# Early x loads from ScalarE's queue, and another order of the first steps on VectorE, in a cross-attention and feed-forward kernel

### What does this kernel compute?

```python
# x (32, 56, 512), ctx (32, 1500, 512); all float32
Q = layernorm(x) @ Wq.T + bq
K = ctx @ Wk.T + bk
x = x + softmax(Q @ K.T / sqrt(512)) @ ctx
x = x + (layernorm(x) @ sign) * softplus(scale)
```

### Which lines change?

The loads of x for steps 1 and 2 are issued by ScalarE, not SyncE. VectorE turns the second third of six pieces before the query bias and adds the first queries afterwards in a row. The statistics of step 1's x come among the last thirds; all of step 2's x comes before the keys of step 1, and the statistics of step 3's x after the softmax bias of step 1. The copies of the first queries go by the piece that needs them, and TensorE waits for two copies a piece instead of eight for four. The softmax bias takes one VectorE operation, not two.

```diff
@@ first_q_spread (ScalarE)
-                for s in (1, 3):
-                    for i in range(QUADS):
-                        f = (i + s) % QUADS
+                for f in range(QUADS):
+                    for s in (1, 3):
+                        i = (f - s) % QUADS
@@ SyncE
-            sp.wait_ge(xn_ready, 1)
-            load_x(1, x_norm, x_norm_loaded)
...
-                if p < 3:
+                if p in (1, 2):
                     next_x(2 * p + 2)
@@ ScalarE, setup
             nc.scalar.activation(unused[:], gabs[:], ACT.Exp, scale=-1.0)
+            act.wait_ge(xn_ready, 1)
+            load_x(act, 1, x_norm, x_norm_loaded)
             x_copy(0, bank_a)
@@ ScalarE, step
                 if is_first(p):
                     x_copy(p + 1, bank_a)
+                    act.wait_ge(xn_ready, 2)
+                    load_x(act, 2, x_norm, x_norm_loaded)
@@ softmax_bias (VectorE)
-                nc.vector.tensor_tensor(cmax[0:R, :], smax[0:R, :], crow[p % RING][0:R, :], ALU.add).then_inc(cmax_ready, 1)
-                dve.wait_ge(cmax_ready, p + 1)
-                nc.vector.tensor_tensor(ebias[0:R, :], crow[p % RING][0:R, :], cmax[0:R, :],
-                                        ALU.subtract).then_inc(ebias_ready, 1)
+                nc.vector.scalar_tensor_tensor(out=ebias[0:R, :], in0=smax[0:R, :], scalar=crow[p % RING][0:R, :],
+                                               in1=crow[p % RING][0:R, :], op0=ALU.add, op1=ALU.subtract,
+                                               reverse1=True).then_inc(ebias_ready, 1)
@@ VectorE, setup
+            dve.wait_ge(first_loaded[1], 32)
+            for j in range(EARLY):
+                turn_thirds(1, 1, j, turned_parts)
             dve.wait_ge(qbias_full, 1)
...
-            dve.wait_ge(first_loaded[1], 32)
-            for j in range(EARLY):
-                turn_thirds(1, 1, j, turned_parts)
-                if j % 2 == 1:
-                    first_q_add(j // 2)
+            for yc in range(C - 1):
+                first_q_add(yc)
             dve.wait_ge(first_loaded[2], 32)
             for j in range(EARLY):
                 turn_thirds(2, 1, j, turned_ready)
                 if j == 1:
-                    for yc in range(EARLY // 2, C):
-                        first_q_add(yc)
+                    first_q_add(C - 1)
             for j in range(EARLY, SLOTS):
+                if j == EARLY + 1:
+                    x_stats(1)
+                    dve.wait_ge(xstat_ready, 2)
                 turn_thirds(1, 2, j, turned_ready)
-            x_stats(1)
-            dve.wait_ge(xstat_ready, 2)
-            turn(0, 0, 0, SLOTS)
-            x_aggregate(1)
-            for j in range(SLOTS + 1, J):
+                if j == EARLY + 1:
+                    x_aggregate(1)
+            for j in range(SLOTS, J):
                 turn(0, 0, 0, j)
@@ VectorE, step
-                    if ahead:
+                    if ahead and p > 1:
                         x_stats(ahead[0])
...
                 softmax_bias(p, par)
-                if ahead and not first:
+                if p == 1:
+                    x_stats(3)
+                    dve.wait_ge(xstat_ready, 4)
+                    x_aggregate(3)
+                elif ahead and not first:
                     x_normalise(ahead[0])
...
                 if first:
...
+                    x_stats(2)
+                    dve.wait_ge(xstat_ready, 3)
+                    x_aggregate(2)
...
                     q_add(q_count(p), bank_c, p + 1, 1, 0, C)
+                    if p == 1:
+                        x_normalise(3)
...
                 row_sums(p)
                 if first:
-                    turns(*nxt, (0, 1, 2, 3))
-                elif not last:
+                    x_normalise(2)
+                    x_turn(2)
+                    c_column(2, p)
+                    turns(*nxt, (0, 1))
+                if not last:
                     turns(*nxt, (2, 3))
@@ score (TensorE)
                 for j in range(J):
+                    if is_first(p):
+                        pe.wait_ge(first_q_spread_act, 2 * j + 2)
                     if is_first(p) and j % QUADS == 0:
-                        pe.wait_ge(first_q_spread_act, 8 * (j // QUADS) + 8)
                         pe.wait_ge(first_q_spread_dve, 2 * (j // QUADS) + 2)
```

More of the change, by code:

```diff
@@ L100, in xattn_ffn_kernel @@
         smax = sb("smax", [128, 1])
-        cmax = sb("cmax", [128, 1])
         ebias = sb("ebias", [128, 1])
@@ L195, in xattn_ffn_kernel @@
         smax_ready = sem("smax_ready")
-        cmax_ready = sem("cmax_ready")
         ebias_ready = sem("ebias_ready")
@@ L252, in x_of, with load_x @@
             return ([2], [3, 4], [5, 6])[p] if p < 3 else [p + 4] if p < STEPS - 4 else []
+        def load_x(queue, p, dst, loaded):
+            src = x_v[bass.ds(p, 1)].rearrange("n b t d -> (n b) t d")
+            for b in range(2):
+                queue.dma_start(dst[b * HALF:b * HALF + T, :], src[b]).then_inc(loaded, 16)
         @block.sync
@@ L266, in load_keys @@
                         sp.dma_start(dst, src).then_inc(loaded or keys_loaded[par], 16)
[L268 to L271, removed]
             def store(p):
@@ L281, in _ @@
             sp.wait_ge(x_zeroed, 2)
-            load_x(0, x_norm, x_norm_loaded)
+            load_x(sp, 0, x_norm, x_norm_loaded)
             for g in range(GROUPS):
                 load_keys(0, 0, g, loaded=first_loaded[g])
-            load_x(0, x_res, x_res_loaded)
+            load_x(sp, 0, x_res, x_res_loaded)
             for c in range(C):
                 sp.dma_start(signs[c][:, :], sign[c * 128:(c + 1) * 128, :]).then_inc(sign_loaded, 16)
-            sp.wait_ge(xn_ready, 1)
-            load_x(1, x_norm, x_norm_loaded)
             sp.wait_ge(setup_mm, C)
@@ L297, in next_x @@
                 sp.wait_ge(xn_ready, u)
-                load_x(u, x_norm, x_norm_loaded)
+                load_x(sp, u, x_norm, x_norm_loaded)
             def step(p, par, half):
@@ L302, in step @@
                     sp.wait_ge(x1_ready, p)
-                    load_x(p, x_res, x_res_loaded)
-                if p < 3:
+                    load_x(sp, p, x_res, x_res_loaded)
+                if p in (1, 2):
                     next_x(2 * p + 2)
@@ L747, in step @@
                 if first:
-                    turns(*nxt, (0, 1, 2, 3))
-                elif not last:
+                    x_normalise(2)
[3 more added lines that the diff above has]
+                if not last:
                     turns(*nxt, (2, 3))
[L751 to L754, removed]
+                if len(ahead) > 1:
+                    x_stats(ahead[1])
+                    dve.wait_ge(xstat_ready, ahead[1] + 1)
                 if not last:
                     turns(*nxt, (4,))
-                if x_late:
-                    x_aggregate(x_late)
                 if len(ahead) > 1:
+                    x_aggregate(ahead[1])
                     c_column(ahead[0], p)
@@ L762, in step @@
                     turns(*nxt, (5, 6))
-                if x_late:
-                    x_normalise(x_late)
-                    x_turn(x_late)
+                if len(ahead) > 1:
+                    x_normalise(ahead[1])
+                    x_turn(ahead[1])
                 if not last:
                     turns(*nxt, (7,))
-                if ahead:
+                if ahead and not first:
                     c_column(ahead[-1], p)
```

### Where does the old version spend its time?

The page is one execution under the profiler, slowest core; times in us unless marked ns, Lnnn a source line. Parts: engine busy times, 40 slices in busy tenths (PEclk is TensorE's granted clock), DMA queues, the critical chain, the costliest instruction groups (busy, mean ns, idle before and its releaser), DMA issues.

```text
span 494.2 us, 13365 instructions
## 1 busy us (share of the span) xinstructions
PE 484.1 (98%) x5690; PEld 275.4 (56%) x5690; DVE 387.6 (78%) x624; ACT 303.4 (61%) x796; POOL 32.1 (7%) x92
## 2 busy tenths in 40 slices
PE   7999999999999999999999999999999999999997
PEld 4565464574736556473645647474655647364545
DVE  2798989879888969888896978888797777778623
ACT  3295668556684966667595766668486626456420
POOL 1100010101001010000101000000100000000000
PEclk9999999999999999999999999999999999999999
DMA  8996855918567391937649193855819284680000
GB/s 280 419 378 277 326 234 188 383 45 336 213 246 324 131 417 61 377 155 295 273 154 409 53 411 131 319 230 202 367 53 423 94 341 190 255 294 20 21 19 19
DMA packets 22336, 115.65 MB, mean 234 GB/s; under 512 B 3481, under 2 KB 3705, under 8 KB 9993
## 3 DMA queue, kind: packets, MB, share of 16 engines
q1 hardware_dynamic: 21776, 114.75, 59.8%
q10 hardware_dynamic: 502, 0.06, 0.1%
HBM read 111.13 MB, written 3.67 MB: 232 GB/s over the span
## 4 chain that ended last, share of the span: by engine, by line
PE 81%; DMA 8%; DVE 6%; ACT 2%; SPq 1%; issue 1%; DVEq 0%
PE attended L847 31%; PE scores L872 28%; PE bank_c L811 8%; DMA keys<-in_ctx 5%; DVE turned L505 3%; PE scores L832 2%; PE bank_a L882 2%; PE bank_a L881 2%; PE bank_a L885 2%; PE scores L902 2%; DMA x_norm<-in_x 2%; DMA keys<-in_L_xattn_Wq 2%; ACT probs L419 1%; DVE gmax L586 1%; PE bank_b L832 1%
## 5 line engine op out<-in xcount | busy, mean ns | idle before, releaser
L505 DVE STREAM_TRANSPOSE turned<-keys 128x768 f32<-128x768 f32 x244 | 219.4, 947 | 3.3 <-DMA keys<-in_ctx 2.3
L872 PE MATMUL scores<-turned,qT 32*56 32x384 f32 (+1 forms) x3072 | 171.0, 478 | 0.8 <-DVE turned L505 0.7
L847 PE MATMUL attended<-keys,probsT 125*56 125x512 f32 x768 | 168.2, 594 | 0.9 <-ACT probsT L378 0.9
L872 PE MATMUL scores<-turned,queries_of 32*56 32x384 f32 (+1 forms) x1024 | 162.2, 478 | 0.0
L378 ACT ACTIVATE probs<-probs 32x128 f32<-32x128 f32 (+1 forms) x240 | 72.1, 300 | 75.5 <-DVE probs L626 70.0
L872 PEld LDWEIGHTS scores<-turned,qT 32*56 32x56 f32 x3072 | 90.2, 124 | 50.3 <-issue 20.6
L847 PEld LDWEIGHTS attended<-keys,probsT 125*56 125x56 f32 x768 | 52.5, 130 | 104.4 <-issue 102.8
L378 ACT ACTIVATE qT<-queries_of 32x448 f32<-32x448 f32 (+2 forms) x182 | 95.6, 525 | 8.5 <-DVE queries_of L578 2.3
L872 PEld LDWEIGHTS scores<-turned,queries_of 32*56 32x56 f32 x1024 | 63.0, 124 | 26.3 <-issue 18.2
L419 ACT ACTIVATE probs<-scores,ebias 120x512 f32<-120x512 f32 x48 | 32.5, 685 | 52.1 <-DVE ebias L593 52.1
L378 ACT ACTIVATE xnT<-xn_turned 32x128 f32<-32x128 f32 (+1 forms) x192 | 56.4, 294 | 8.1 <-DVE xn_turned L548 3.6
(11 more groups left out here) (120 smaller groups left out, 339.7 us busy)
## 6 DMA issues: line engine op xcount, KB each, us to landing
keys<-in_ctx SPq DMA_DIRECT2D x95, 1024.0 KB, 8.6
x_norm<-in_x SPq DMA_DIRECT2D x32, 112.0 KB
x_res<-in_x SPq DMA_DIRECT2D x32, 112.0 KB
out<-x1n SPq DMA_DIRECT2D x30, 112.0 KB
keys<-in_ctx SPq DMA_DIRECT2D x1, 896.0 KB
keys<-in_L_xattn_Wk SPq DMA_DIRECT2D x1, 768.0 KB, 6.6
keys<-in_L_xattn_Wq SPq DMA_DIRECT2D x1, 768.0 KB, 8.5
probsT<-in_L_ffn_sign SPq DMA_DIRECT2D x2, 256.0 KB, 20.4
```

The lines of the kernel that those rows point to most:

```text
L505: nc.vector.transpose(turned[:, j % SLOTS, :, :, :, :].rearrange("p g b k c -> p (g b k) c"), keys[par][:, :, :, :, QUAD * j:QUAD * (j + 1 ...
L847: mm = pe.matmul(attended[b * HALF:b * HALF + T, :], probsT[0:Q, k, b * HALF:b * HALF + T], keys[par][0:Q, g, b, k - KPG * g, :], start=(k ...
L872: mm = pe.matmul(columns[b * HALF:b * HALF + T, :, :, 0:n], q, turned[rows, j % SLOTS, :, b, :, 0:n], start=(j == 0), stop=(j == J - 1))
```

### How fast was the old version?

| | |
|---|---|
| time, median of 3 runs (lowest to highest) | 496.21 us (495.55 to 497.02) |
| profiled execution: time, span | 495.8 us, 494.2 us |
| TensorE busy in the span | 484.1 us (98%) |
| VectorE busy | 387.6 us (78%) |
| ScalarE busy | 303.4 us (61%) |
| mean DMA rate | 234 GB/s |
| granted TensorE clock | 1.0 in all slices |

### What was expected?

TensorE, busy 98% of the span from the fourth step, sets the pace. Gains of 0.9 + 1.3 = 2.2 us plus 0.19 us for the bias gave 496.2 - 2.4 = 493.8 us, taken as 494.0 us, range 492.5 to 496.2 us.

### What happened to the run time?

About level: a run takes 0.25% more time than it did.

The changed kernel took 497.16 us (median of 22 runs, 495.54 to 498.70), the kernel before 496.07 us beside it (494.43 to 497.76): ratio 1.0025, 95% interval 1.0015 to 1.0035. It is slower by about 1.1 us, and the time lies outside the predicted range.

What follows compares the result with a forecast made beforehand.

Steps and rivals of the forecast that it cites:

- the first turn begins perhaps half a microsecond later: VectorE, step 1: with x of step 2 done before the keys, the first key turn starts perhaps half a microsecond later.
- strongest way to slower: ScalarE's queue: x lands at about 50 us, VectorE stands before step 1's turns, 498 us; slower in all 0.09.
- The sum between the turns: VectorE, step 1: about 3.3 us of work on x of steps 2 and 3 removed from between key turns.
- The 1.3 us that the prediction wanted from step 1's scores: TensorE, step 1: scores ran 1.3 us over 10.53 us because keys were turned late; all 1.3 us won.
- The setup term: Start and step 0: earlier last keys and x of step 1 bring step 0's attention to about 45.1 us; 0.9 us.
- The bias in one operation: Softmax bias on VectorE: one operation saves 0.19 us, worth that only in the last step.

### Why was the prediction wrong?

**The main cause.** Forecast was 494.0 us, faster; measured were 497.16 us, slower by 0.25%. The change put all work on x of step 2 ahead of the 16 key turns of step 1 on VectorE, while the load of that x could be issued only when x of step 1 had been normalised out of the same tile, at 40.76 us. The x landed at 47.9 us, 6.78 us after its second half was issued. VectorE stood 3.08 us for it, did the work, and began the turns at 51.62 us instead of 47.28 us. The last turn of step 1 ended 0.96 us later (68.36 us against 67.40 us), so did the scores that wait for it, and TensorE, which sets the pace from there to the end, carried the loss along. With this part alone in the old kernel the ratio was 1.0042 (1.0027 to 1.0058); with this part alone undone in the new kernel 0.999 (0.9975 to 1.0005), or 495.15 us, some 2 us less than the changed kernel; with this part alone, in the same order but its x loaded some 8 us earlier into an idle tile, 1.0001 (0.9983 to 1.0019).

**The step that failed: "the first turn begins perhaps half a microsecond later".** The prediction moved all work on x of step 2 ahead of step 1's key turns and priced that at half a microsecond. The first turn began 4.34 us later. Of that 0.65 us are x landing at 47.93 us instead of the keys at 47.28 us, and 3.69 us the work behind it: statistics, query addition, row sums, normalisation, turn and row product, all of which stand behind the wait for x in VectorE's program order. The prediction let that work fill VectorE's idle time ahead of the keys, without asking when x could be there. It had the danger as its strongest way to slower (x at about 50 us, 498 us); that was the likely case, not the unlikely one.

**The sum between the turns was right.** The prediction estimated that 3.3 us of work on x would go from between the turns. First turn 4.34 us later less 3.3 us gives a last turn about 1.0 us later; measured 0.96 us.

**The 1.3 us that the prediction wanted from step 1's scores were won in the profile, with x loaded early.** The old kernel with the part on x of step 2 alone, its x loaded early, took 10.49 us for the scores of step 1, where they had taken 11.8 us, and its attention of step 1 began at 75.1 us, against 76.5 us in the kernel before. So the place of the gain was right and the landing of its operand was wrong. The time didn't keep the gain (495.73 us, against 495.74 us beside it): 0.6 us were won in the median span, and 0.5 us more were spent outside it.

**The setup term was too large: 0.9 us forecast, 0.1 to 0.2 us found.** Turning the second third of the keys before the query bias was to fill VectorE's idle time, so that the last keys and x of step 1 come over a microsecond earlier and TensorE loses nothing in step 0. But these keys had not landed when VectorE came to them. VectorE's timeline of the changed kernel:

```profile
21.23 2.08 DVE L521 STREAM_TRANSPOSE turned<-keys 128x256 f32<-128x256 f32 x6 [1.51 <-DMA keys<-in_ctx]
...
24.29 0.33 DVE L560 TENSOR_SCALAR queries_of<-bank_c,qbias 128x112 f32<-128x112 f32 x1 [0.67 <-PE bank_c L834]
...
27.43 0.77 DVE L521 STREAM_TRANSPOSE turned<-keys 128x256 f32<-128x256 f32 x2 [0.53 <-DMA keys<-in_ctx]
...
34.63 3.51 DVE L507 STREAM_TRANSPOSE turned<-keys 128x768 f32<-128x768 f32 x4
```

Together these are 2.71 us of waits, where the kernel before had 2.27 us for the bias and 0.36 us for the first keys. The idle time changed its cause and stayed. The last key turn of step 0 ended at 38.14 us, against 38.27 us. TensorE's wait of 0.44 us for x of step 1 went, but its scores of step 0 took 0.3 us more, for a reason that no run shows. In the changed kernel these scores began 0.61 us later than before, as the weight products ended later, and the attention of step 0 0.44 us later: 0.17 us won. With the setup kept and x of step 2 put back they began 0.27 us earlier, and the attention 0.34 us earlier: 0.07 us won.

**The statistics of step 3's x after the softmax bias** made TensorE wait 0.18 us for the normalised x. From the end of the last turn to the attention of step 1 it takes 9.50 us in the changed kernel and 9.51 us with x of step 2 put back, but 9.14 us in the kernel before: the move costs 0.36 us there, and takes 0.65 us of statistics from ahead of the last turn. With them put back ahead of the last turn the ratio was 1.0032 (1.0015 to 1.0050), no better than with them moved. They are not the main cause.

**The bias in one operation** takes 0.22 us, where the two took 0.35 us from start to end: 0.13 us, not 0.19 us. In the last step TensorE's wait for the first exponentials fell from 0.36 us to 0.21 us.

**Left open.** About 0.3 us of the difference lie outside the span (1.91 us against 1.60 us). The time there goes with the number of x that ScalarE loads, whatever else is changed: 1.60 us with none, 2.12 to 2.13 us with one (three kernels), 1.86 to 1.91 us with two (four kernels); why, no run shows. Nor does any run explain the stalls of TensorE in step 0's scores, or settle whether the late load on ScalarE's queue costs something inside the span by itself.

### What carries over to other kernels?

Work moved ahead of a wait fills idle time only if its operand is there: take the operand's landing, not the idle time, as its start, and look what stands behind it in program order. A load into a tile that is still in use can't be issued earlier by giving it another queue; a tile that happens to be idle can take it. And a wait that disappears from an engine's list can come back under another name, as the bias wait did as a wait for keys.

### What did the runs show of the hardware?

A small load issued while large ones were in flight took long on its own queue as well. The x of 0.23 MB took 6.78 us from its second issue in the changed kernel, and 6.10 us in the old kernel with the part on x of step 2 alone. Loaded early into the idle tile there, it was issued at 32.7 us, with keys still in flight all along; its packets moved between 36 and 41 us, and none from 34 to 36 us (DMA queues, 34 to 36 us; q1 is SyncE's, and q10, ScalarE's, has no line):

```profile
q1 hardware_dynamic: 111, 0.79, 95.5%
```

So the second queue didn't let x pass what was in flight; about 3 us went by before its first packet. The Trainium skill says in "DMA: Bandwidth & Descriptors", section "Issuing engines are not separate DMA queues", that DMAs of all issuing engines run on the same 16 DMA engines and interleave, and that several issuers save only issue time. These traces agree (q10's packets at 16.2% of the engines beside q1's 21.8% from 44 to 48 us). The same page's section "Latency and other measured facts" of the Trainium skill gives about 600 ns to the first byte of a DMA from a hardware queue, as these two are. Here, with keys in flight, none of x's packets moved in the 3 us from 41 to 44 us, and the measurement decides.

TensorE stood 0.67 to 1.57 us in the scores of step 0 in four of the profiled kernels, waiting for nothing that the profile shows; no such wait is listed for the kernel before or the changed one. In two of the four the granted clock then fell from 1.00 to 0.50, that is from 2.4 to 1.2 GHz. After a stall of 1.57 us (changed kernel, x of step 2 loaded early) it was low from about 40 us to 46 us and back at 1.00 from 48 us; the products for the queries of step 1, 3.83 us at full clock, took 5.38 us. After one of 1.48 us (changed kernel, statistics of step 3's x put back) it was low from about 42 us to 48 us, and they took 6.31 us. After stalls of 1.47 us and 0.67 us it stayed at 1.00.
